# A graph layer whose keys and values move from the node stage into the edge loop, as plain fp32 products

## The edit

The first stage, the constants and the edges become one program without a barrier (`graph`), the node loop written out. Its buffers lie in the edges' gather buffers. It makes the projection (three fp32r products, as before) and stores the normalised turned tile, but no keys or values. In the edge loop each two groups load one stored tile again and make its keys and values as plain fp32 products (two per half, where six fp32r ones were), with their norms and dots behind them; the inverse root is an exponential of a logarithm. To free three banks, the right scores, the turned ends and the carried sums share banks with one buffer each, and TensorE waits for VectorE ahead of writing one. Ahead of the last four groups the loop stops for the matrix `mix`. The bias comes in later, as a product of one row in `combine_and_route`, so the stored sum of `x` and bias goes away; the clearing of `aggregate` is issued by ScalarE.

```diff
-            def keys_and_values(i, b):
-                pe.wait_ge(kn_ok[b], i)
-                pe.wait_ge(vc_ok[b], i)
-                for h in range(2):
-                    columns = slice(h * INNER, (h + 1) * INNER)
-                    for k in range(KC):
-                        last = product(pkv[b][h][:, :], b, k, wkv_high[:, k, columns], wkv_low[:, k, columns])
-                last.then_inc(kv_ok[b], 1)
...
-        pR, pA, pO, pC = [ps("R0"), ps("R1")], ps("A"), [ps("O0"), ps("O1")], ps("C")
-        pW = ps("W")
+        pRB, pAC, pO, pW = ps("RB"), ps("AC"), [ps("O0"), ps("O1")], ps("W")
+        pK, pV, pD = ps("K"), ps("V"), ps("D")
+        pR, pB, pS = pRB[:, 0:ET * HT], pRB[:, ET * HT:ET * HT + 4 * H], pRB[0:1, ET * HT + 4 * H:ET * HT + 5 * H]
+        pA, pC = pAC[0:H, 0:2 * P], pAC[0:1, 2 * P:2 * P + DIM]
...
+        def tile_of(i, b, d):
+
+            u, q = i + (b // 2 - d) // 2, (b // 2 - d) % 2
+            return u, q, not isinstance(i, int) or 0 <= 2 * u + q < NT
...
+            def load_again(u, q):
+                sp.wait_ge(kv_ok, since(2 * u + q - 1))
+                hold(sp)
+                sp.dma_start(xT_again[:, q, :, :].rearrange("p k n -> p (k n)"), xnT_d[ds(2 * u + q, 1), :, :].rearrange("o p n -> (o p) n")
+                             ).then_inc(again_in[q], 16)
...
+            for t in range(NT):
+                if t + 2 < NT:
+                    moments(t + 2)
+                if t + 1 < NT:
+                    low_nodes(t + 1)
+                if t + 2 < NT:
+                    normalise(t + 2)
...
+            def variances(u, q):
+                dve.wait_ge(sq_ok, 4 * u + 2 * q + 2)
+                dve.tensor_reduce(var[:, q, :], sq.rearrange("p (g d) -> p g d", d=MDIM), AX.X, ALU.add).then_inc(var_ok, 1)
...
+                if front and b % 2 == 0 and kv_there:
+                    scale_keys(kv_u, kv_q)
...
+                if front and b % 2 and var_there:
+                    variances(var_u, var_q)
...
+            def squares_and_values(u, q):
+                act.wait_ge(kv_ok, 2 * u + q + 1)
+                act.wait_ge(var_ok, 2 * u + q)
+                for h, p in enumerate((pK, pV)):
+                    act.activation(sq[:, h * INNER:(h + 1) * INNER], p[:, :], ACT.Square).then_inc(sq_ok, 1)
+                act.wait_ge(dots_ok, since(2 * u + q - 1))
+                act.activation(vc[:, q, :], pV[:, :], ACT.Copy).then_inc(vc_ok, 1)
+
+            def inverse_roots(u, q):
+                act.wait_ge(scale_ok, 2 * u + q + 1)
+                act.activation(log_scale[:, q, :], scale[:, q, :], ACT.Ln).then_inc(log_ok, 1)
+                act.wait_ge(log_ok, 2 * u + q + 1)
+                act.wait_ge(kn_ok, since(2 * u + q - 1))
+                act.activation(rr[:, q, :], log_scale[:, q, :], ACT.Exp, scale=-0.5).then_inc(rr_ok, 1)
...
+            for t in range(NT):
+                if t + 1 < NT:
+                    turn_nodes(t + 1)
+                project(t)
...
+            def keys_and_values(u, q):
+                pe.wait_ge(centred, 1)
+                pe.wait_ge(again_in[q], 16 * u + 16)
+                pe.wait_ge(kn_ok, 2 * u + q)
+                pe.wait_ge(vc_ok, 2 * u + q)
+                pe.wait_ge(sq_ok, 4 * u + 2 * q)
+                for h, p in enumerate((pK, pV)):
+                    columns = slice(h * INNER, (h + 1) * INNER)
+                    for k in range(KC):
+                        last = pe.matmul(p[:, :], xT_again[:, q, k, :], wkv[:, k, columns], start=(k == 0), stop=(k == KC - 1))
+                last.then_inc(kv_ok, 1)
...
             def step(i, b, front, back, carried):
+                g, c, u = place(i, b)
                 if front:
                     turn_ends(i, b)
                     scores(*after(i, b))
+                    pe.wait_ge(rscan_ok, g + 1)
+                    pe.wait_ge(lscan_ok, g + 1)
                 if carried:
                     carry(*before(*before(i, b)))
                 if front:
@@ -923,21 +918,42 @@
                 if back:
                     sums(*before(i, b))
                     add_carried(*before(i, b))
-
-
-            pe.matmul(pC[0:1, 0:AGG], zeros[:, 0:1], zeros[:, 0:AGG], start=True, stop=True).then_inc(carry_up[1], 1)
+                if front:
+                    t, q, there = tile_of(i, b, 3) if b % 2 else tile_of(i, b, 2)
+                    if there:
+                        (dots if b % 2 else keys_and_values)(t, q)
...
-                    last = pe.matmul(pm[b][:, 0:DIM], xT[:, t % B, k * P:(k + 1) * P], mix[:, k, :], start=(k == 0), stop=(k == KC - 1))
-                last.then_inc(mixed, 1)
+                    pe.matmul(pm[b][:, 0:DIM], xT[:, t % B, k * P:(k + 1) * P], mix[:, k, :], start=(k == 0), stop=False)
+                pe.matmul(pm[b][:, 0:DIM], ones[0:1, :], bias[:, :], start=False, stop=True).then_inc(mixed, 1)
```

More of the change, by code:

```diff
@@ L67, in build @@
         mix = ctx.enter_context(nc.sbuf_tensor("mix_matrix", [P, KC, DIM], F32))
[L68 to L72, removed]
+        graph(nc, x, w_n, w_nT, attn_lr, w_kvT, w_q, w_oT, src, dst, dst_first, dst_last, dst_head, dst_tail, dst_before, dst_after, dst_cols,
+              mask, epro, attn_m, ident, iota_row, iota_col, zeros, eps_col, mix, xnT_d, table, er_table, pens_d, agg_d)
+        feed_forward(nc, x, xnT_d, agg_d, mix, b_out, router, w1T, w3T, w2T, ident, eps_col, zeros, out)
 def turns(eng, count, last=False):
@@ L116, in tools, with graph @@
     return sb, ps, sem, sems, hold
[L119 to L144, removed]
+def graph(nc, x, w_n, w_nT, attn_lr, w_kvT, w_q, w_oT, src, dst, dst_first, dst_last, dst_head, dst_tail, dst_before, dst_after, dst_cols,
+          mask, epro, attn_m, ident, iota_row, iota_col, zeros, eps_col, mix, xnT_d, table, er_table, pens_d, agg_d):
+    GA = NG + 2
+    H, TT = GHEADS, TYPES
     WID = DIM + 2 * HT
@@ L485, in edges @@
-def edges(nc, src, dst, dst_first, dst_last, dst_head, dst_tail, dst_before, dst_after, dst_cols, mask, epro, attn_m,
-          ident, iota_row, iota_col, zeros, table, er_table, pens_d, agg_d):
-    GA = NG + 2
-    H, TT = GHEADS, TYPES
+    XB = 4
+    F32R = mybir.dt.float32r
     with ExitStack() as ctx:
@@ L526, in edges, with at_home @@
-        indices_in, chain_in, small_in = sem("indices_in"), sem("chain_in"), sem("small_in")
+        pT, pP = pO, [pK, pV]
+        in_G = G[:, :, :, :].rearrange("p b t n -> p (b t n)")
+        homes = iter(range(0, NBUF * ET * ROW + 1, 2 * DIM))
+        def at_home(width):
+            first = next(homes)
+            for _ in range(-(-width // (2 * DIM)) - 1):
+                next(homes)
+            return in_G[:, first:first + width]
+        xt = at_home(XB * DIM).rearrange("p (b n) -> p b n", b=XB)
@@ new lines, in graph @@
+        xn, xT = (at_home(2 * DIM).rearrange("p (b n) -> p b n", b=2) for _ in range(2))
+        xT = xT.rearrange("p b (k n) -> p b k n", k=KC)
+        proj = at_home(2 * WID).rearrange("p (b n) -> p b n", b=2)
+        wn_T = at_home(KC * DIM).rearrange("p (k n) -> p k n", k=KC)
+        lr = at_home(KC * 2 * HT).rearrange("p (k n) -> p k n", k=KC)
+        wcat = at_home(KC * WID).rearrange("p (k n) -> p k n", k=KC)
+        wcat_high, wcat_low = sb("wcat_high", [P, KC, WID], F32R), sb("wcat_low", [P, KC, WID], F32R)
@@ new lines, in graph @@
+        var, spread = sb("var", [P, 2, GROUPS]), sb("spread", [P, 2, GROUPS])
+        scale, log_scale, rr = (sb(n, [P, 2, MHEADS]) for n in ("scale", "log_scale", "rr"))
+        kn, vc = sb("kn", [P, 2, INNER]), sb("vc", [P, 2, INNER])
+        dT, t1 = sb("dotsT", [P, PAIRS, P]), sb("t1", [P, PAIRS, DIM])
+        blank, numbers, const_ok = sem("blank"), sem("numbers"), sem("const")
+        node_weights, kv_weights, cleared = sem("node_weights"), sem("kv_weights"), sem("cleared")
+        scores_folded, wcat_ready, centre, centred, high_weights, low_weights = (
+            sem(n) for n in ("scores_folded", "wcat_ready", "centre", "centred", "high_weights", "low_weights"))
@@ new lines, in graph @@
+        x_in = sems("x_in", XB)
+        xT_stored, proj_stored, again_in = (sems(n) for n in ("xT_stored", "proj_stored", "again_in"))
+        stats_ok, mv_ok, sd_ok, rs_ok, xn_ok, turned, xT_ok, xT_high_ok, xT_low_ok, projected, proj_ok = (
+            sem(n) for n in ("stats", "mv", "sd", "rs", "xn", "turned", "xT", "xT_high", "xT_low", "projected", "proj_ok"))
+        kv_ok, sq_ok, var_ok, spread_ok, scale_ok, log_ok, rr_ok, kn_ok, vc_ok, dots_ok = (
+            sem(n) for n in ("kv", "sq", "var", "spread", "scale", "log", "rr", "kn", "vc", "dots"))
@@ L534, in edges, with groups, run @@
+        def groups(eng):
+            def run(body):
+                body(0)
+                body(1)
+                with eng.Fori(2, 25) as i:
+                    body(i)
+                body(25)
+                body(26)
+            return run
         idx_ok = sems("idx")
@@ L556, in _, with load_nodes, keep_nodes @@
```

(229 more changed lines are left out.)

465 lines of the change are left out of this document (118 added, 347 removed).

## The program it belongs to

```python
xn = layernorm(x)
# graph attention: 8 heads of 32, 4 edge types
feat = xn @ W_n
e = leaky_relu((einsum(el[src], mask) + einsum(er[dst], mask) + einsum(em, mask)) / 3)
a = softmax of e over the edges of one target
gnn = segment_sum(feat[src] * a, dst)
# linear attention: 8 heads of 64
q, k, v = split(xn @ w_qkv.T)
k, v = instance_norm(k), instance_norm(v)      # per node and head
mix = (q @ (k.T @ v) / N) @ w_out.T + b_out
x = x + gnn + mix
x = x + experts(layernorm(x))
```

## The kernel as it stood

| what | value |
|---|---|
| median of three runs | 2328.94 us (2326.3 to 2329.53) |
| the profiled execution's own time, and its span | 2322.45 us, 2320.9 us |
| TensorE busy, its granted clock | 2004.6 us (86%), 0.888 |
| VectorE, ScalarE, GpSimd busy | 72%, 46%, 52% |
| data moved | 420.91 MB, mean 181 GB/s |

### Profiler output for the unedited kernel

How to read it: one execution, slowest core, us unless ns; L and a number is a source line. 1 busy time by engine, 2 the same in 40 slices (tenths; PEclk the granted TensorE clock), 3 DMA queues, 4 the chain that set the end, 5 groups by cost and what they waited for, 6 DMA issues and landing times. The chain is left out here.

```text
span 2320.9 us, 45883 instructions
## 1 busy us (share of the span) xinstructions
PE 2004.6 (86%) x12054; PEld 1679.2 (72%) x12054; DVE 1674.3 (72%) x4225; ACT 1068.7 (46%) x2281; POOL 1208.6 (52%) x1299
## 2 busy tenths in 40 slices
PE   4999938988888888989888867529999999999997
PEld 4888826666666666666666655429999999999996
DVE  4888857777777778777777688716666766667665
ACT  2555513333333333333333255416666666666664
POOL 2555546777777777777777407722222222222222
PEclk8999958788989888787888887559999999999998
DMA  6333356666666666666677468667777777777775
GB/s 217 110 111 109 99 159 183 191 197 191 194 193 196 194 192 197 189 193 191 198 194 195 136 188 251 215 162 194 186 186 184 193 191 189 185 191 196 189 185 141
DMA packets 251693, 420.91 MB, mean 181 GB/s; under 512 B 48934, under 2 KB 171884, under 8 KB 251524
## 3 DMA queue, kind: packets, MB, share of 16 engines
q1 hardware_dynamic: 184868, 257.78, 34.9%
q0 software_dynamic: 66784, 162.69, 29.9%
HBM read 342.42 MB, written 79.57 MB: 182 GB/s over the span
## 5 line engine op out<-in xcount | busy, mean ns | idle before, releaser
L633 POOL DMA_INDIRECT edge_G<-node_table,edge_idx x784 | 750.3, 957 | 244.3 <-issue 235.7
L1644 POOL DMA_INDIRECT out_x<-ffn_y,ffn_tags x108 | 200.4, 1856 | 583.1 <-ACT ffn_y L1754 556.1
L908 PE MATMUL edge_O<-edge_G,edge_oh 128*128 128x264 f32 x1568 | 472.7, 464 | 0.0
L908 PEld LDWEIGHTS edge_O<-edge_G,edge_oh 128*128 128x128 f32 x1568 | 354.0, 233 | 75.1 <-issue 0.5
L833 ACT ACTIVATE edge_W<-edge_q 128x56 f32<-128x56 f32 x112 | 24.8, 221 | 615.1 <-DVE edge_q L738 615.1
L872 PE MATMUL edge_R<-edge_erw,edge_oht 128*128 128x32 f32 x1582 | 218.5, 294 | 94.6 <-ACT edge_oht L806 94.3
L872 PEld LDWEIGHTS edge_R<-edge_erw,edge_oht 128*128 128x128 f32 x1582 | 210.2, 213 | 118.3 <-issue 71.2
L1657 DVE TENSOR_TENSOR ffn_w_low<-ffn_w_whole,ffn_w_high 128x1368 fp32r<-128x1368 f32 x165 | 265.7, 1637 | 26.0 <-ACT ffn_w_high L1740 26.0
L1740 ACT ACTIVATE ffn_w_high<-ffn_w_whole 128x1368 fp32r<-128x1368 f32 x165 | 228.6, 1385 | 7.8 <-DMA ffn_w_whole<-in_w2T 6.0
L753 DVE TENSOR_TENSOR edge_G<-edge_G,edge_W 128x1792 f32<-128x1792 f32 x112 | 225.6, 2014 | 0.2 <-ACT edge_W L833 0.2
L1689 DVE TENSOR_TENSOR ffn_h_low<-ffn_h,ffn_h_high 114x512 fp32r<-114x512 f32 x162 | 112.2, 692 | 113.3 <-ACT ffn_h_high L1772 113.3
(11 more groups left out here) (297 smaller groups left out, 5545.0 us busy)
## 6 DMA issues: line engine op xcount, KB each, us to landing
edge_dstb<-in_dst_cols SPq DMA_DIRECT2D x114, 448.0 KB
ffn_w_whole<-in_w1T SPq DMA_DIRECT2D x56, 684.0 KB, 4.9
ffn_w_whole<-in_w3T SPq DMA_DIRECT2D x56, 684.0 KB, 6.3
ffn_w_whole<-in_w2T SPq DMA_DIRECT2D x56, 684.0 KB
aggregate<-edge_osum SPq DMA_DIRECT2D x112, 132.0 KB, 2.3
ffn_xr<-rows_by_expert SPq DMA_DIRECT2D x56, 258.0 KB, 2.8
edge_G<-node_table,edge_idx POOLq DMA_INDIRECT x784
node_table<-proj_proj POOLq DMA_DIRECT2D x50, 144.0 KB, 2.1
```

What stands on the lines that cost most here:

```text
L633: pool.indirect_dma_start(G[:, b, t, :], None, table, bass.IndirectOffsetOnAxis(idx[:, half, b, t:t + 1], 0)).then_inc(gathered[b], 16)
L908: pe.matmul(pO[c][:, 0:AGG], oh[:, c, t, :], G[:, b, t, 0:AGG], start=(t == 0), stop=False)
L1644: pool.indirect_dma_start(out, bass.IndirectOffsetOnAxis(tags[:, b, tt, 0:1].bitcast(I32), 0), y[:, b, tt, :], None, bounds_check=NODES - ...
```

## Timing with the edit

Run time went up by 27.8%.

The changed kernel takes 2975.57 us (median of four runs, 2965.21 to 2977.73) against 2327.62 us before, also of four runs: 1.2776 times as long, 95% interval 1.2743 to 1.2809. The runs further down have runs of the kernel before of their own beside them: 2321.57 us for the first three, 2323.28 us for the last two. The profiled spans are 2963.5 and 2320.9 us. Cut at the first gather and at the first product behind the edges, they compare as follows (us, from the timelines; the last line is worked out).

A forecast was written before the change was run, and what follows sets the result against it. TensorE was to bound the edges at 9.8 us a group, in place of GpSimd. About 128 us saved at the front, against 110 in the edges and some 8 for mixing matrix and bias, gave near -10 us: 2320 us, range 2250 to 2400.

The forecast's parts named there:

- The step that failed: Edges: the limit moves from GpSimd, 8.7 us a group, to TensorE at 9.8 us a group.
- The named risk: Edges: TensorE staying at clock 0.86 or shared banks' waits give 10.5 us a group, about 2390 us; slower had chance 0.43.
- The front: First stage without keys, values and dots: 2.5 to 3.2 us a tile, gathers from near 183 us, about 128 us saved.
- The edges with the wait gone: Edge loop with the returned work: a hundred groups at 1.1 us more, costing 110 us.
- Eight records of 512 columns: Keys and values in the edges, as fp32 products on TensorE: about 3.75 us.
- The 6.9 us of TensorE's work in a group: Edges before the change: some 6.9 us of TensorE work a group, plus 1 to 2 us waiting for one-hot rows.
- 10.5 us for a group with keys and values: Edges: TensorE's group with keys and values becomes about 10.5 us, the one with dots and variances about 9.1.
- The bias product: One-row product adding the bias: with the mixing matrix inside the loop, some 8 us more together.

## Review

### Why the prediction was wrong

**The main cause: a wait in SyncE's queue.** The change took 648 us more, and one wait makes 524 of them: the second loading of a node tile stands first in SyncE's work of every second group and waits there for a product that TensorE makes at the end of that same group. The columns, features and scores of the group after next are issued behind it, so ScalarE gets its columns late and TensorE stands for some 10 us ahead of the right scores in every two groups (63.0 us in 200 us, which hold some six such pairs of groups). With that load held back by one tile, so that the product it waits for is two groups old, and nothing else changed, the kernel took 2451.71 us instead of 2975.57. With a wait like it put alone into the kernel before, at the same place and for the sums that end the running group, that kernel took 2833.85 us instead of 2321.57. The two steps, 524 us out and 512 us in, name the cause from both sides. The Trainium skill's page "Perfetto Trace Analysis", section "Sequencer Loop", has "Read the next instruction" as the first step of each engine's sequencer; the trace agrees as to the order, with nothing from SyncE between 783.81 us and the load at 802.33, and the columns only at 805.32.

**The step that failed.** The prediction said that the limit moves from GpSimd to TensorE at 9.8 us a group, and it compared only the engines that compute. SyncE was counted as free. The line of the diff that holds the wait was in view, with its tile number two ahead and its buffer shared by every second tile; what was not done was to ask in which group TensorE sets that semaphore, and what stands behind the wait in the queue. A group measured 15.8 us (31.6 us for two, the dots' 1547.5 us over 49 steps).

**The named risk had the wrong mechanism.** For a slower end the prediction named a TensorE that stays at 0.86 or the waits for shared banks, with 2390 us. The clock did fall, to 0.77, but as a result: the wait alone, put into the kernel before, brought it from 0.86 to 0.72, and with the wait taken out of the new kernel it was 0.90, with the banks still shared. In that last run TensorE stood idle for 14.4 of 200 us, 13.4 of them for one-hot rows and none for VectorE, which is what the shared banks would have made it wait for.

**The front was right in kind.** The first gather was forecast near 183 us and came at 160.8, so 150 us were saved instead of 128. A node tile takes 2.3 us (three successive copies of turned tiles start at 62.02, 64.30 and 66.56 us), under the 2.5 to 3.2 that were estimated.

**The edges with the wait gone are mis-sized too.** Forecast were 1.1 us more a group and some 110 us; with the load held back the edges took 1226.6 us against 1029.0, 198 us more, and a group 10.8 us. Eight records of 512 columns were put at 3.75 us and measured 3.7 at full clock (1.98 and 1.88 us, overlapping by 0.16), so that term held. What it was added to was too small. The 6.9 us of TensorE's work in a group were read from one group at full clock, while 177.55 us busy for 160 gathers, 7 a group, make 7.8 us a group on average; and 10.5 us for a group with keys and values leave no room for waiting, since 6.9 and 3.75 make 10.65 already. With the load held back a group had 10.0 us of busy TensorE and 0.7 us of waiting for one-hot rows (185.60 and 13.4 us for 130 gathers). That adds up to the time, but it does not price the products: with half of those for keys and values left out too, the edges gained 22 us, and the clock fell from 0.90 to 0.81. What would shorten these edges is open: the two table loads of 1283 ns that each tile adds on ScalarE did not lengthen the wait for one-hot rows (0.7 us a group, 0.9 before), but neither they nor the shared banks were tried alone, nor were three fp32r products in this loop.

**The bias product was put at almost nothing.** The matrix inside the loop and the bias together were to cost 8 us. The bias product alone cost 80 us: with the load held back and this product left out the kernel took 2371.98 us instead of 2451.71. Its own 1.2 us a tile are 60 us; it kept the whole stage at a granted clock of 0.50, where the mixing products took 634 instead of 380 ns. Given 128 rows in place of one, it cost some 9 us (2380.8 us).

Put together from the profiled spans: 516 us for the wait (edges of 1742.3 against 1226.6 us), 198 us for the edges' new work, 79 us behind the edges, less 150 us at the front, make the 643 us.

### What to carry to other kernels

For each wait that is put into a queue that only issues transfers, find out at which point of which turn its semaphore is set, and what is queued behind it; here a prefetch that waits for the end of the running turn held back every load behind it. When no engine is busy after a change, follow the idle time from engine to engine until it ends at a queue. Taking the wait out of the new kernel and putting it alone into the old one were two small edits, and together they settled it.

### What the runs showed of the hardware

Less work for TensorE need not make a loop shorter: with half of the products of keys and values gone, TensorE's busy share stayed at 185 of 200 us while the clock went from 0.90 to 0.81, and two groups went from 21.6 to 21.2 us where 1.9 us of work had gone.
